# Six page merges in one run on VectorE, and one chunk of Q instead of two rotated inside the loop

### What is the reference?

```python
x = x + einsum('bct,bcd->bdt', x, weights[conditions])        # layer 0, gathered weights

# layer 1: attention with a paged cache of blocks of 16 keys, window of 128
q, k, v = x @ Wq.T, x @ Wk.T, x @ Wv.T                        # 8 query heads, 4 key heads of 32
q, k = rope(rms(q, q_norm_scale), pos), rope(rms(k, k_norm_scale), pos)
k_blocks = k_blocks.at[blk, :, off, :].set(k)                 # write the 32 new rows of each sequence
v_blocks = v_blocks.at[blk, :, off, :].set(v)
k_all, v_all = k_blocks[block_tables], v_blocks[block_tables]
p = softmax(where(allowed, q @ k_all * SCALE, -inf))          # allowed: the last 128 positions
x = x + (p @ v_all) @ Wo.T
```

### What was edited?

The late chunks of Q, whose rotation is left to the attention stage, are now one (chunk 7) and not two (6 and 7), and chunk 6 is rotated whole, last. The order of the chunks is 0, 1, 2, 3, 4, 7, 5, 6. VectorE runs all six merges one after the other, behind the sum of chunk 7, and chunk 4 is now rotated ahead of them; ScalarE issues the six stores in one run. The unrolled part of VectorE's attention stage is four tiles and not eight. On the sync queue the filling of `new_rows` and the load of x's third quarter move ahead of the loads of `wq` and `wo`; the turning of these two weights moves from tile 12 to tile 20 on TensorE, and the copies of the result from tile 13 to tile 21 on ScalarE. The unused products before the first scores are 6, 3 and 1 calls and not 4, 6 and 1.

```diff
--- before.py
+++ after.py
@@ -275,9 +275,8 @@
         KEY_STEPS = ((5, 7), (13, 15), (21, 23), (29, 31), (None, None))
 
         QC, QN = 8, NT // 8
-        Q_ORDER = (0, 1, 2, 6, 3, 7, 4, 5)
-        MERGED_AT = (5, 6, 7)
-        Q_LATE = (6, 7)
+        Q_ORDER = (0, 1, 2, 3, 4, 7, 5, 6)
+        Q_LATE = (7,)
         Q_AT = [Q_ORDER.index(n) for n in range(QC)]
         Q_TILES = [QN * n + k for n in Q_ORDER for k in range(QN)]
 
@@ -342,12 +341,12 @@
             load_w(sp, slice(0, 8), l0_first_in, (0, 1))
             load_w(sp, slice(8, NT), l0_in, (0, 1))
             load_x(1)
+            fill = new_rows.rearrange("(n r) c -> n (r c)", r=BLOCK // 2)
+            sp.dma_start(fill, k_blocks.rearrange("n g o d -> n (g o d)")[0:fill.shape[0], :]).then_inc(rows_filled, 16)
+            load_x(2)
             sp.dma_start(W_RAW[:, 0:2, :], wq.rearrange("(o p) d -> p o d", p=P)).then_inc(wq_in, 16)
             for o in range(2):
                 sp.dma_start(W_RAW[:, 4 + o, :], wo[P * o:P * (o + 1), :]).then_inc(wo_in, 16)
-            fill = new_rows.rearrange("(n r) c -> n (r c)", r=BLOCK // 2)
-            sp.dma_start(fill, k_blocks.rearrange("n g o d -> n (g o d)")[0:fill.shape[0], :]).then_inc(rows_filled, 16)
-            load_x(2)
             load_x(3)
 
             sp.wait_ge(rows_out, 16 * NT)
@@ -738,17 +737,13 @@
             dve.tensor_copy(idx_upd, PS[6][:, NG:2 * NG]).then_inc(idx_set, 1)
             rotate_q(1)
             rotate_q(2)
-            only_sum_q(6)
             rotate_q(3)
-            for i in range(0, 2):
-                lay_back(i)
+            rotate_q(4)
             only_sum_q(7)
-            for i in range(2, 4):
-                lay_back(i)
-            rotate_q(4)
-            for i in range(4, 6):
+            for i in range(2 * WR):
                 lay_back(i)
             rotate_q(5)
+            rotate_q(6)
             dve.tensor_copy(REPEAT.rearrange("p (r t) -> p r t", t=T),
                             c("eye_t").unsqueeze(1).to_broadcast([P, P // T, T])).then_inc(repeat_set, 1)
             turn_q(0, 0)
@@ -823,10 +818,10 @@
 
             for half in range(2):
                 turn(KG, KT, k_in, kt_set, 0, 0, half)
-            for n in range(8):
-                stage(n, n % 4, n // 4)
+            for n in range(4):
+                stage(n, n, 0)
                 rotate_late(n)
-            with dve.Fori(2, NT // 4 - 1) as i:
+            with dve.Fori(1, NT // 4 - 1) as i:
                 for m in range(4):
                     stage(4 * i + m, m, i)
             for n in range(NT - 4, NT + 3):
@@ -883,7 +878,7 @@
                     keep_x1(j + 1)
                 if j:
                     keep_kv(j - 1)
-                if j == 13:
+                if j == 21:
                     for o in range(2):
                         act.wait_ge(turned, 3 + o)
                         act.activation(*((WO_T[:, :], PS[7][:, :]), (WQ_T, PS[6][:, :]))[o], ACT.Copy).then_inc(kept_w, 1)
@@ -906,10 +901,9 @@
                 act.wait_ge(q_summed, n + 1)
                 act.activation(sd, ss, ACT.Sqrt, bias=c("eps"), scale=1.0 / HD).then_inc(q_root, 1)
 
-            def store_merged(k):
-
-                for i in range(2 * k, 2 * k + 2):
-                    kv, j = LAYS[i]
+            def store_merged():
+
+                for i, (kv, j) in enumerate(LAYS):
                     act.wait_ge(laid, i + 1)
                     act.dma_start(upd[kv][P * j:P * (j + 1), :], BASE[j][kv]).then_inc((upd_k_stored, upd_v_stored)[kv][j], 16)
 
@@ -930,8 +924,8 @@
                 if n >= 2:
                     act.wait_ge(q_rstd, n - 1)
                 square_q(n)
-                if n in MERGED_AT:
-                    store_merged(MERGED_AT.index(n))
+                if n == 6:
+                    store_merged()
             root_q(QC - 1)
 
 
@@ -1059,7 +1053,7 @@
                     project_kv(j - 1)
                 if j == 5:
                     spread_rows()
-                if j == 12:
+                if j == 20:
                     other_weights()
             project_kv(NT - 1)
 
@@ -1083,9 +1077,9 @@
 
             pe.wait_ge(idx_set, 2)
             pe.wait_ge(q_rstd, QC - 1)
-            stay_busy(4, 7)
+            stay_busy(6, 7)
             pe.wait_ge(k_in[0], 32)
-            stay_busy(6, 7)
+            stay_busy(3, 7)
             pe.wait_ge(kt_set, 1)
             stay_busy(1, 7)
```

### Where does the old version spend its time?

How to read it: one execution, slowest core, us unless ns; L and a number is a source line. 1 busy time by engine, 2 the same in 40 slices (tenths; PEclk the granted TensorE clock), 3 DMA queues, 4 the chain that set the end, 5 groups by cost and what they waited for, 6 DMA issues and landing times.

```text
span 409.1 us, 13102 instructions
## 1 busy us (share of the span) xinstructions
PE 351.5 (86%) x5070; PEld 263.6 (64%) x5070; DVE 346.7 (85%) x662; ACT 270.9 (66%) x870; POOL 214.5 (52%) x238
## 2 busy tenths in 40 slices
PE   0469899998334389999999999999999999999995
PEld 0248787787223134777677777777777777777774
DVE  6984889899579738999999999989899899899842
ACT  1257767664222103987688988878888788788781
POOL 5000468787902145676466666666577576574200
PEclk9999999999956879999899999999999999999999
DMA  5998761663699642224322422433423433332001
GB/s 182 225 442 308 234 240 55 240 226 113 237 413 412 267 161 87 89 77 129 125 88 91 144 99 93 134 124 98 133 83 113 139 103 103 130 109 90 18 27 40
DMA packets 28039, 63.63 MB, mean 156 GB/s; under 512 B 12875, under 2 KB 21995, under 8 KB 23184
## 3 DMA queue, kind: packets, MB, share of 16 engines
q0 software_dynamic: 11760, 33.16, 24.5%
q1 hardware_dynamic: 13280, 23.62, 17.0%
q10 hardware_dynamic: 2976, 6.55, 4.4%
HBM read 93.08 MB, written 21.50 MB: 280 GB/s over the span
## 4 chain that ended last, share of the span: by engine, by line
PE 52%; DVE 22%; issue 10%; POOL 7%; DMA 5%; ACT 3%; SPq 0%; POOLq 0%; DVEq 0%; ACTq 0%
PE bank L1143 13%; PE bank L1109 9%; PE bank L1153 7%; POOL new_rows L392 6%; PE bank L1121 6%; PE bank L1130 6%; DVE arena L761 5%; DVE arena L769 4%; PE bank L1006 3%; PE bank L1101 3%; DVE arena L730 3%; PE bank L1082 3%; DMA arena<-new_rows 2%; PE bank L1001 2%; DMA updated_v<-arena 1%
## 5 line engine op out<-in xcount | busy, mean ns | idle before, releaser
L761 DVE STREAM_TRANSPOSE arena<-arena 128x1024 f32<-128x1024 f32 x64 | 121.4, 1899 | 4.4 <-DMA arena<-updated_k,ints 4.4
L946 ACT ACTIVATE arena<-bank,arena 128x176 f32<-128x176 f32 x256 | 100.2, 407 | 28.4 <-DVE arena L769 27.8
L769 DVE TENSOR_REDUCE arena<-bank 128x2 f32<-128x352 f32 x128 | 59.7, 507 | 21.6 <-PE bank L1109 21.6
L1143 PEld LDWEIGHTS bank<-arena 88*64 88x64 f32 x2048 | 64.9, 138 | 16.2 <-issue 11.4
L1143 PE MATMUL bank<-arena 88*64 88x32 f32 x2048 | 72.0, 224 | 2.7 <-ACT arena L946 1.9
L953 ACT ACTIVATE arena<-bank 88x512 f32<-88x512 f32 x128 | 69.0, 590 | 1.4 <-PE bank L1121 1.4
L437 POOL TENSOR_SCALAR arena<-consts,small 128x176 f32<-128x176 f32 x32 | 28.6, 894 | 64.6 <-PE bank L1109 64.5
L392 POOL DMA_INDIRECT new_rows<-arena,ints x32 | 38.1, 1190 | 46.1 <-DMA new_rows<-in_k_blocks 34.9
L959 ACT ACTIVATE arena<-bank 88x512 f32<-88x512 f32 x64 | 38.1, 595 | 29.3 <-PE bank L1130 29.1
L1109 PE MATMUL bank<-arena 32*64 32x176 f32 x1024 | 52.9, 320 | 0.0
L946 ACT ACTIVATION_READ_ACCUMULATOR arena<-bank,arena 128x1 f32 x256 | 52.8, 206 | 0.0
(11 more groups left out here) (147 smaller groups left out, 539.7 us busy)
## 6 DMA issues: line engine op xcount, KB each, us to landing
arena<-new_rows SPq DMA_DIRECT2D x3, 2048.0 KB, 12.4
x_res<-in_x SPq DMA_DIRECT2D x4, 1024.0 KB, 17.6
out<-arena SPq DMA_DIRECT2D x32, 128.0 KB, 1.7
updated_k<-arena ACTq DMA_DIRECT2D x3, 1024.0 KB, 8.8
updated_v<-arena ACTq DMA_DIRECT2D x3, 1024.0 KB, 9.0
consts<-in_consts SPq DMA_DIRECT2D x1, 885.5 KB, 5.2
l_rows<-q_rows SPq DMA_DIRECT2D x1, 512.0 KB, 3.0
new_rows<-arena,ints POOLq DMA_INDIRECT x32, 3.1
```

Source lines behind the costliest of these rows:

```text
L761: dve.transpose(turned[p][:, cols].rearrange("p (g k o) -> p g o k", g=G // 2, o=BLOCK), buf[p][:, cols].rearrange("p (g o d) -> p g o d", ...
L769: ins = dve.tensor_reduce(NMAX[m][:, 2 * r:2 * r + 2], S_PS[2 * c_ + r][:, 0:2 * KEYS].rearrange("p (y k) -> p y k", k=KEYS), AX.X, ALU.min)
L946: ins = act.activation(PR[c_][:, u, :], S_PS[2 * c_ + r][:, KEYS * y:KEYS * (y + 1)], ACT.Exp, bias=NMAX[m][:, u:u + 1], scale=-1.0, accum ...
L1143: ins = pe.matmul(O_PS[c_][64 * x:64 * (x + 1), 64 * y + HD * r:64 * y + HD * (r + 1)], PT[m % 4][0:CH, at_:at_ + 64], VR[n2][0:CH, from_: ...
```

### What were the times without the change?

| what | value |
|---|---|
| time, median of 3 runs | 412.06 us (410.96 to 412.42) |
| the profiled execution's own time | 410.87 us |
| its span in the profile | 409.1 us |
| mean granted TensorE clock | 0.961 of full speed |
| TensorE busy (PE) | 351.5 us, 86% |
| VectorE busy (DVE) | 346.7 us, 85% |
| ScalarE busy (ACT) | 270.9 us, 66% |
| GpSimd busy (POOL) | 214.5 us, 52% |
| chain that ended last, by engine | PE 52%; DVE 22%; issue 10%; POOL 7%; DMA 5%; ACT 3% |
| moved by DMA | 63.63 MB, mean 156 GB/s |

### What was expected?

Between 45 and 218 us the attention stage was taken to wait for the pages, after which TensorE sets the pace. Terms of 1.9 + 2 + 3.5 + 3, about 10.4 us saved, gave 401.8 us, range 398 to 407.

### What happened to the run time?

Run time went down by 2.5%.

The kernel after takes 401.1 us (median of 4 runs, 399.82 to 402.2), the kernel before 411.51 us in the same comparison: a ratio of 0.9747, 95% interval 0.970 to 0.9795. Executions of low mean granted clock (9 of 29 of the kernel before in this study, 424.9 to 437.03 us at a clock of 0.896 to 0.925, where the others had 0.951 to 0.961; none of 10 of the kernel after) are left out of the ratios.

What follows compares the result with a forecast made beforehand.

Steps and rivals of the forecast that it cites:

- The rows: Scatters on GpSimd, waiting 2.09 us for the second chunk of keys, start and end about 1.9 us earlier with the weights moved.
- the same order, so no loss there: At the kernel's start, the filling and the third quarter of x still come in the same order, at no loss.
- The merges: Before attention: six merges end near 127.5 us, not 135.3; DMA limits the last store's gain to some 2 us more.
- From gather to pages: Ahead of attention: gather of the new pages starts near 136.5 us, and the pages are there near 141.5.
- The unused products: On TensorE, between the pages' arrival and the first score: fewer calls bring the score some 3.5 us sooner.
- Late rotations of tiles 4 to 7: In attention: four tiles without late rotations take 30 us, not 33.1, at TensorE's 7.5 us per tile; 3 us less.
- The rival: TensorE's clock stays lower through the first tiles, as fewer products warm it; ends near 415 us; chance of slower 0.03.

### Why the prediction held in sum, and which steps missed

The forecast was 401.8 us for a measured 401.1, as the sum of four terms worth 10.4 us: new rows written earlier (1.9), six merges of pages in one run (2), fewer unused products ahead of the first score (3.5) and no late rotations of Q in tiles 4 to 7 (3). Measured, the gain is 10.4 us, but the terms were not all that size, and that the sum agrees so well is luck in part: the first, third and fourth terms were too small and the second too large. The profiled execution of the first session ran 1.1 us over the median; a second profile of the kernel after (time 400.95 us, span 399.1) shows the split more cleanly: against before it leads by 2.80 us when the first keys can be turned (142.38 against 145.18 us), by 6.74 at the first line reduction, by 6.73 at tile 4, by 9.92 at tile 12 and by 10.0 at the end.

**The main cause** is thus threefold: the pages come 2.8 us earlier, the first score follows them 3.9 us faster, and tiles 4 to 11 lose 3.2 us of rotations on VectorE. The 2.8 us are the work of the moves on the sync queue and of the weights' turning alone: kernels with these and with the merges still split had the pages at 141.95, 142.19 and 143.01 us, after's two traces at 142.08 and 142.38. The run of six merges adds nothing to it that after's own traces show (up to 1.2 us in four related kernels).

**The rows, forecast at 1.9 us: under-sized.** The forecast had the scatters of new rows wait for the second chunk of keys, behind two copies of weights on ScalarE at 48.49 us. That was right: with the copies gone the chunk was ready at 52.55 us and not 55.12. The last scatter starts 3.29 us earlier. Of this, 2.20 us are there at the fifth scatter (53.73 against 55.93 us); the fill of `new_rows`, which the first scatter waits for, landed 1.57 us earlier too, so GpSimd was free in time to use it, a part that the forecast counted at nothing ("the same order, so no loss there"). The rest, 1.09 us, is shorter instructions behind the fifth scatter: 28 scatters took 32.7 instead of 33.2 us and the four gathers among them 5.4 instead of 6.1. Single traces of kernels with the early moves start the last scatter anywhere from 100.19 to 101.78 us, and in three of them the scatters still waited 1.95 to 4.06 us for the chunk. No run moved the fill alone or the weights alone.

**The merges, forecast at 2 us beyond that: about 1 at the gather of the new keys, and none at the keys.** The mechanism held: six merges in one run ended 8 us earlier on VectorE, and DMA, at 320 to 440 GB/s from 104.5 to 136 us but for one slice, let the gather start only 4.0 us earlier, 3.3 of which are the scatters. With the merges split again on the kernel after, they end 3.8 us later and the gather is about 1 us later, once the later scatters of that execution are taken off. The forecast put the gather's start near 136.5 us and it came at 136.22, a good number from two wrong sizes. Its rate of "about 420 GB/s" before was 402 as a mean of the slices from 108 to 139 us. The Trainium skill, page "DMA: Bandwidth & Descriptors", section Bandwidth, gives 425 GB/s for a 16 MB load. The fuller slices of this trace, 407 to 440 GB/s of loads and stores together, lie close to it.

**From gather to pages: a step that the forecast left out.** It assumed the 5 us of before. They became 5.86 and 6.29 us in the two traces of after (4.92 before), which gave back about 1 us, all that the merges had gained: behind the last scatter the keys came after 41.75 and 41.77 us, against 41.56 before. The gather's instruction itself took 1.74 and 2.00 us instead of 1.07, while a store was still landing. The store does not explain it: with the unused products of before put back the instruction took 1.00 us, again beside a store still landing, and the keys came after 4.89 us. The cause stays open.

**The unused products, forecast at 3.5 us: 3.9 in the second trace, 2.4 in the first.** These are products on TensorE that nobody uses, two to a call. Fewer calls count, and so does the clock that they meet. From keys to first score it was 7.73 us before (7 calls, the first of them at half clock), 6.2 us with the same 7 calls put back into the kernel after (full clock), 5.35 us with 4 calls and the clock falling among them, and 3.80 us with 4 calls at full clock, when turning the keys, 3.65 us, is the limit. So about 2.4 us are the calls and 1.5 us the clock. The forecast said that the clock "has less time to fall"; it did fall in one of two executions, after the same idle gap of 2.2 us. On time, the 7 calls put back measured 403.76 us against 401.1 and 401.78 for after; the profiled execution had lost 1.0 us of it at its end, where the clock fell ahead of the last products. The Trainium skill, "TensorE: Matmul & The Clock Gate", part on the clock gate, says that the number of products at the low clock at a kernel's start varies from run to run of one kernel. The two traces show the like behind an idle gap.

**Late rotations of tiles 4 to 7, forecast at 3 us: 3.2.** VectorE's four tiles shrank by 5.4 us, and TensorE's own pace gave 2.2 back by tile 12, as the loop's pace of 7.53 us per tile let one expect. (The forecast had its 7.5 us from 191.5 us over 24 tiles, which is 8.0 unless the tail is taken off. It also let attention wait for the pages until 218 us; the first score was at 152.91 us, and in these tiles VectorE was the one that was full, 7.93 of every 8 us.) With these four rotations left out of a kernel that had only the early moves, its lead over before grew by 3.2 us from tile 4 to tile 12. Put back into the kernel after, with a second late chunk of Q, they cost 2.2 us over the same tiles.

**The rival, that the clock stays low in the first tiles and eats the gain, did not come true for this kernel, but the danger was real and lay elsewhere.** The early moves alone (fill, third quarter of x and the turning of the weights) made the kernel slower: 421.9 to 440.4 us in all eight runs; in the two traces TensorE idled 1.2 us behind VectorE and its clock then stayed at half for over 40 us. Without the rotations of tiles 4 to 7 the same kernel took 405.95 us. With two late chunks put back into the kernel after, two of four runs took 420 and 435 us. None of the 32 runs of kernels without rotations in these tiles passed 407.6 us. The forecast priced the rotations at the time they take and missed that they also put the clock at risk. Without them it can fall as well, but in the one trace that has it in these tiles it was back after about 3 us. Why all eight runs of the early moves were slow, where 9 of 29 of before were, stays open; no run separates the fill and the load of x from the turning of the weights.

### What carries over to other kernels?

When a queue is full for 30 us, work moved ahead of it on an engine buys only what reaches the queue's own end; price it by the bytes, not by the engine's lead (here 8.0 us of lead became about 1). Price work on an engine that holds up TensorE twice: by its time, and by the idle time that it causes, after which the granted clock here stayed at half for over 40 us in some executions. Follow a lead through fixed points of the work (keys, first score, tiles 4 and 12, end): a total that fits can hide two terms that miss. A part of a change can be a loss alone and a gain in company, so a set of moves should be measured as a set as well as one by one.

### What was not expected of the hardware?

The granted clock of TensorE fell to 0.5 (its 1.2 GHz level) behind short idle times in a stretch otherwise busy: 0.47 us with two late chunks put back into the kernel after, 0.92 in the kernel before, 1.23 with the early moves alone. The length of the gap alone does not decide it: 0.92 us was followed by a fall in the trace below, and 0.90 and 0.92 us by none in the two traces of the early moves alone. In the kernel before, rows of 8 us around the fall, in tile 5:

```profile
186.00:194.00 8.00, 7.81 (x160) 5.92 (x158) 7.93 (x18) 6.21 (x22) 5.12 (x6) 1.00 0.37 118
194.00:202.00 8.00, 7.08 (x123) 5.30 (x120) 7.93 (x18) 5.73 (x21) 5.11 (x6) 0.84 0.36 118
202.00:210.00 8.00, 8.00 (x146) 6.01 (x146) 7.93 (x18) 6.07 (x23) 3.88 (x5) 0.95 0.19 66
210.00:218.00 8.00, 7.38 (x145) 5.53 (x144) 7.93 (x18) 6.20 (x23) 5.48 (x7) 1.00 0.37 110
```

Here it recovered within about 3 us. With the early moves alone it stayed at 0.5 from 208 to 250 us in one trace and from 206 to 276 in the other, with TensorE shown busy throughout. The pace of the work bears the clock out: a tile took 13.3 us there, and 7.5 us at full clock. The Trainium skill, "TensorE: Matmul & The Clock Gate", part on the clock gate, has a caveat that the clock was seen held at a quarter for over 50 us on trn2. These traces show holds of over 42 and 70 us, at half.
